# Matmuls on zeros in TensorE's gaps, and another order of transposes, in a fused convolution, attention and MoE kernel

## The edit

Three more places get matmuls on zeros: after the matmul of layer zero's group moments (3), after layer zero's last products (7), and after the transposes of the normalised x (2); the start gets 7 in place of 6. TURNS has five parts in place of six, in banks 7, 1, 2, 7, 1. On PE, relative matmuls of all pairs, the scores of the second set of heads and `others(3)` now stand ahead of the first transposes of probabilities. On VectorE, the relative parts of pairs 2 and 3 come ahead of the scores of heads 4 to 7, it copies parts 1, 2 and 4, and the reciprocal of the sums stands ahead of the last copy. On ScalarE the copy of v stands behind two exponentials, and it copies parts 0 and 3.

```diff
--- before.py
+++ after.py
@@ -34,7 +34,7 @@
 NEXT = OWN + 1
 PAIRS = HEADS // 2
 
-TURNS = ((0, 2), (2, 4), (4, 5), (5, 6), (6, 7), (7, 8))
+TURNS = ((0, 2), (2, 4), (4, 6), (6, 7), (7, 8))
 EXPERTS, FF = 8, 512
 FT = FF // P
 TILES = EXPERTS * FT
@@ -42,7 +42,7 @@
 SCALE = float(C) ** -0.5
 HIGHEST = 3.0e38
 H_BANKS, Y_BANKS, AHEAD = 3, 2, 2
-START_FILL, GROUP_FILL, SOFT0_FILL, NORM_FILL = 6, 1, 1, 7
+START_FILL, MOMENTS_FILL, GROUP_FILL, SOFT0_FILL, LN_FILL, XN_FILL, NORM_FILL = 7, 3, 1, 1, 7, 2, 7
 
 
 E_IDENT, E_GROUP, E_VEC = 0, 128, 256
@@ -202,7 +202,7 @@
         v1_ps = bank[0][:, 0:TT * C]
         qk_ps = [bank[3 + hd % IN_SET][:, 0:T] for hd in range(HEADS)]
 
-        s1T_ps = [bank[n][:, 0:(to - at) * T] for (at, to), n in zip(TURNS, (7, 7, 7, 1, 2, 3))]
+        s1T_ps = [bank[n][:, 0:(to - at) * T] for (at, to), n in zip(TURNS, (7, 1, 2, 7, 1))]
         o1T_ps, rsum1T_ps, ffn_ps = bank[0][:, 0:SETS * P], bank[7][:, 0:SETS * P], bank[6][:, 0:C]
         xmT_ps, logits_ps = bank[1][:, 0:P], bank[2][:, 0:EXPERTS]
         h_banks, y_banks = [3, 6, 7], [4, 5]
@@ -294,10 +294,6 @@
             for g in range(SETS):
                 act.wait_ge(k1_full, g + 1)
                 nc.scalar.activation(k1[:, g], k1_ps[g], ACT.Identity, bias=vec(V_BK1 + g)).then_inc(k1_ready[g], 1)
-            act.wait_ge(v1_full, 1)
-            act.wait_ge(v1_zeroed, 1)
-            nc.scalar.copy(v1[:, :, :, 0:DH], v1_ps.rearrange("p (m h d) -> p m h d", m=TT, h=HEADS)).then_inc(v1_ready, 1)
-
             def l1_exp(hd):
                 act.wait_ge(s1_ready, hd + 1)
                 nc.scalar.activation(s1[:, hd], s1[:, hd], ACT.Exp, bias=ntop1[:, hd:hd + 1], scale=-1.0,
@@ -308,10 +304,17 @@
                 act.wait_ge(s1T_full, n + 1)
                 nc.scalar.copy(s1T[:, at:to].rearrange("p h b t -> p (h b t)"), s1T_ps[n]).then_inc(s1T_ready[n], 1)
 
-            for hd in range(HEADS):
+            l1_exp(0)
+            l1_exp(1)
+            act.wait_ge(v1_full, 1)
+            act.wait_ge(v1_zeroed, 1)
+            nc.scalar.copy(v1[:, :, :, 0:DH], v1_ps.rearrange("p (m h d) -> p m h d", m=TT, h=HEADS)).then_inc(v1_ready, 1)
+            for hd in range(2, 5):
                 l1_exp(hd)
-                if hd in (3, 4):
-                    l1_turn(hd - 3)
+            l1_turn(0)
+            for hd in range(5, HEADS):
+                l1_exp(hd)
+            l1_turn(3)
             act.wait_ge(rsum1T_full, 1)
             nc.scalar.copy(rsum1T[:].rearrange("p g t -> p (g t)"), rsum1T_ps).then_inc(rsum1T_ready, 1)
 
@@ -466,16 +469,21 @@
                 dve.wait_ge(s1T_full, n + 1)
                 nc.vector.tensor_copy(s1T[:, at:to].rearrange("p h b t -> p (h b t)"), s1T_ps[n]).then_inc(s1T_ready[n], 1)
 
-            for pair in range(PAIRS):
+            for pair in range(2):
                 l1_relative(pair)
                 l1_scores(2 * pair)
                 l1_scores(2 * pair + 1)
-            for n in range(2, len(TURNS)):
-                l1_turn(n)
+            for pair in range(2, PAIRS):
+                l1_relative(pair)
+            for hd in range(IN_SET, HEADS):
+                l1_scores(hd)
+            l1_turn(1)
+            l1_turn(2)
             dve.wait_ge(p1_ready, HEADS)
             mark(nc.vector.reciprocal(rsum1[:], sum1[:]))
             settle()
             nc.vector.tensor_copy(rsum1_wide[:], rsum1[:].unsqueeze(2).to_broadcast([P, HEADS, ROWS])).then_inc(rsum1_ready, 1)
+            l1_turn(4)
             dve.wait_ge(rsum1T_ready, 1)
             dve.wait_ge(mix1_full, 1)
             nc.vector.tensor_tensor(o1T[:].rearrange("p g t -> p (g t)"), o1T_ps, rsum1T[:].rearrange("p g t -> p (g t)"),
@@ -559,6 +567,7 @@
 
             pe.wait_ge(moments0_ready, 1)
             mm(gn_ps, e_sb[:, E_GROUP:E_GROUP + P], moments0[:]).then_inc(gn_full, 1)
+            keep_clock(bank[0][:], MOMENTS_FILL)
 
             pe.wait_ge(w0_in, 16)
             mm(wvp_ps, w0(W_V), w0(W_P)).then_inc(wvp_full, 1)
@@ -613,6 +622,7 @@
                 last.then_inc(mix0_full, 1)
 
 
+            keep_clock(bank[0][:], LN_FILL)
             pe.wait_ge(a_in, 16)
 
             pe.wait_ge(x1_ready, TT)
@@ -620,6 +630,7 @@
                 pe.wait_ge(xn_ready, m + 1)
                 nc.tensor.transpose(xnT_ps[m], xn[:, m], ident).then_inc(xnT_full, 1)
 
+            keep_clock(bank[1][:], XN_FILL)
             pe.wait_ge(xnT_act, 1)
             pe.wait_ge(xnT_dve, 1)
             for g in range(SETS):
@@ -677,11 +688,9 @@
                 at, to = TURNS[n]
                 pe.wait_ge(p1_ready, to)
                 if n in (1, 2):
-                    pe.wait_ge(s1T_ready[n - 1], 1)
-                if n in (3, 4):
-                    pe.wait_ge(rel_ready, n)
-                if n == 5:
-                    pe.wait_ge(s1_ready, IN_SET + 1)
+                    pe.wait_ge(rel_ready, n + 2)
+                if n >= 3:
+                    pe.wait_ge(s1T_ready[n - 3], 1)
                 for hd in range(at, to):
                     for b in range(TT):
                         c = ((hd - at) * TT + b) * P
@@ -709,22 +718,20 @@
                 last = mm(v1_ps[:, m * C:(m + 1) * C], xnT[:, tile(m)], a_sb[:, A_V:A_V + C])
             last.then_inc(v1_full, 1)
             relative(2)
-            l1_turn(0)
             relative(3)
             l1_qk(1)
             others(2)
+            others(3)
+            l1_turn(0)
             l1_turn(1)
             pe.wait_ge(v1_ready, 1)
             l1_mix(0)
-            others(3)
+            l1_turn(2)
             l1_mix(1)
-            l1_turn(2)
             l1_turn(3)
             l1_mix(2)
             l1_turn(4)
             l1_mix(3)
-            l1_turn(5)
-            l1_mix(4)
 
             pe.wait_ge(rsum1_ready, 1)
             for g in range(SETS):
```

## The program it belongs to

```python
# layer 0: group norm, 1x1 convolutions, one head of attention over the image
hn = group_norm(x, gamma, beta)                      # 32 groups
q, k, v = conv1x1(hn, Wq, bq), conv1x1(hn, Wk, bk), conv1x1(hn, Wv, bv)
attn = softmax(einsum('bcm,bcn->bmn', q, k) * C ** -0.5, axis=2)
x = x + conv1x1(einsum('bcn,bmn->bcm', v, attn), Wp, bp)
t = to_tokens(x)                                     # (4, 256, 128)
# layer 1: 8 heads of 16, relative positions by a skew
xn = layernorm(layernorm(t)) * ln_g + ln_b
q, k, v = split(xn @ w_qkv + b_qkv)                  # by head
scores = (einsum('bhqd,bhkd->bhqk', q, k) + skew(einsum('bhqd,khd->bhqk', q, p))) / sqrt(128)
t = t + (softmax(scores) @ v) @ w_ffn + b_ffn
# MoE: 8 experts of 128 -> 512 -> 128, the best two of each token
n = layernorm(t)
t = t + sum(combine[:, e] * (gelu(n @ W1[e] + b1[e]) @ W2[e] + b2[e]) for e in range(8))
```

## Baseline

| | before |
|---|---|
| time, median of 3 runs | 67.52 us (67.49 to 67.53) |
| the profiled execution | 66.99 us |
| its span, slowest core | 65.2 us |
| PE, PEld busy | 55.0, 45.0 us |
| VectorE, ScalarE, GpSimd busy | 29.5, 23.4, 7.0 us |
| mean granted TensorE clock of the slowest core | 0.880 |
| share of PE in the chain that ended last | 43% |
| last products of layer zero on PE | from 12.90 us, 1.13 us |
| layer one's first queries and keys on PE | from 17.80 us, 2.05 us |
| first scores' matmuls of layer one (`l1_qk(0)`) | from 25.61 us, 1.24 us |
| `others(0)`, relative 1, `others(1)` | from 26.77 us, 3.06 us |
| granted clock by windows, 18 to 27 us; 27 to 29 us; 29 to 52 us | 0.50; 0.99; 1.00 |
| layer one's attention output scaled (`o1T`) | 42.52 us |
| MoE's first matmul | 46.32 us |

### One profiled run, no edit

The page is one execution under the profiler, slowest core; times in us unless marked ns, Lnnn a source line. Parts: engine busy times, 40 slices in busy tenths (PEclk is TensorE's granted clock), DMA queues, the critical chain, the costliest instruction groups (busy, mean ns, idle before and its releaser), DMA issues.

```text
span 65.2 us, 1041 instructions; the slowest of 8 cores (63.3 to 65.2 us)
## 1 busy us (share of the span) xinstructions
PE 55.0 (84%) x372; PEld 45.0 (69%) x372; DVE 29.5 (45%) x105; ACT 23.4 (36%) x74; POOL 7.0 (11%) x19
## 2 busy tenths in 40 slices
PE   2976999860499999999699989788799999999950
PEld 1335979740278888699578846362699999999940
DVE  1055229856420961377506754344157344313550
ACT  5230362700222020003934650281089743673300
POOL 6103000007100790000000000003000000000000
PEclk9999999999655555799999999999999988888886
DMA  0969999899999871000000000000000000000001
GB/s 0 176 110 300 286 314 292 271 312 294 313 343 342 332 281 50 0 5 0 0 0 0 0 0 10 0 0 0 0 5 0 0 0 0 10 0 0 0 0 40
DMA packets 1445, 6.66 MB, mean 102 GB/s; under 512 B 288, under 2 KB 672, under 8 KB 1184
## 3 DMA queue, kind: packets, MB, share of 16 engines
q1 hardware_dynamic: 1440, 6.59, 33.8%
HBM read 6.53 MB, written 0.07 MB: 101 GB/s over the span
## 4 chain that ended last, share of the span: by engine, by line
PE 43%; issue 33%; DMA 6%; DVE 6%; POOL 6%; SPq 1%; POOLq 1%; DVEq 0%
PE bank L534 41%; DMA w_sb<-in_w_l 6%; POOL aq L254 5%; POOL rstd L247 1%; DVE x L407 1%; POOLq L78 1%; DVE stats L412 1%; DVE xn L433 1%; PE bank L621 1%; DVE turned L446 1%; SPq L218 1%; DVE xnT L437 1%; SPq L217 1%; DVE xm L493 1%; DVE acc L528 1%
## 5 line engine op out<-in xcount | busy, mean ns | idle before, releaser
L328 ACT ACTIVATE h<-bank,m_sb 128x128 f32<-128x128 f32 x32 | 9.0, 379 | 7.4 <-PE bank L534 7.4
L534 PEld LDWEIGHTS bank<-b_sb,aq 128*128 128x128 f32 x64 | 8.7, 212 | 1.4 <-issue 1.2
L534 PE MATMUL bank<-xmT,w_sb 128*128 128x128 f32 x64 | 9.2, 294 | 0.5 <-DVE xmT L495 0.5
L534 PE MATMUL bank<-b_sb,aq 128*128 128x128 f32 x64 | 9.4, 299 | 0.0
L534 PE MATMUL bank<-w_sb,h 128*128 128x128 f32 x64 | 9.2, 300 | 0.0
L534 PEld LDWEIGHTS bank<-xmT,w_sb 128*128 128x128 f32 x64 | 8.4, 207 | 0.6 <-issue 0.6
L534 PEld LDWEIGHTS bank<-w_sb,h 128*128 128x128 f32 x64 | 8.7, 215 | 0.0
L534 PE MATMUL bank<-zeros 128*128 128x512 bf16 (+1 forms) x15 | 5.3, 489 | 1.2 <-DVE zeros L350 1.2
L528 DVE SCALAR_TENSOR_TENSOR acc<-bank,comb,acc 128x128 f32<-128x128 f32 x8 | 2.8, 351 | 7.6 <-PE bank L534 7.6
L461 DVE CUSTOM_DVE_ANT_0 s<-bank,s 128x256 f32<-128x256 f32 x8 | 3.3, 424 | 4.1 <-PE bank L534 4.0
L303 ACT ACTIVATE s<-s,ntop 128x256 f32<-128x256 f32 x8 | 4.0, 502 | 2.6 <-DVE ntop L461 2.6
(11 more groups left out here) (120 smaller groups left out, 66.5 us busy)
## 6 DMA issues: line engine op xcount, KB each, us to landing
w_sb<-in_w SPq DMA_DIRECT2D x2, 2048.0 KB, 17.9
b_sb<-in_l_pos SPq DMA_DIRECT2D x1, 897.0 KB, 7.4
b_sb<-in_b SPq DMA_DIRECT2D x1, 512.0 KB, 21.1
a_sb<-in_l_in SPq DMA_DIRECT2D x1, 320.0 KB, 8.6
w_sb<-in_w_l SPq DMA_DIRECT2D x1, 256.0 KB, 4.2
e_sb<-in_early SPq DMA_DIRECT2D x1, 142.0 KB, 3.1
x_sb<-in_x SPq DMA_DIRECT2D x1, 128.0 KB, 2.6
out<-acc SPq DMA_DIRECT2D x1, 64.0 KB, 1.6
```

The lines of the kernel that those rows point to most:

```text
L328: nc.scalar.activation(h[:, e, f], bank[h_banks[e % H_BANKS]][:, f * P:(f + 1) * P], ACT.Gelu_apprx_tanh, bias=m_sb[:, M_B1 + tile:M_B1 + ...
L534: return nc.tensor.matmul(dst, lhsT, rhs, start=start, stop=stop)
```

## A guess before measuring

The prediction took the kernel to be bound by TensorE where the change acts. Gains of 3.6 us (clock) and 0.7 us (order), less 0.3 us given back, made 4.0 us: 67.5 to 63.5 us, range 62.0 to 65.2 us.

## On the chip

Run time went down by 10.6%.

The change makes the kernel faster by 10.6%: the ratio of its time to that of the kernel before is 0.894, with a 95% interval of 0.890 to 0.899, from ten executions of each. In microseconds that is from a median of 67.4 to about 60.2 (67.37 times 0.894), 7.1 us less. The ratio leaves out executions over 1.5% above the fastest, in which one core, or two cores of one die, end late. The median of all ten of the changed kernel is 60.6 us, 6.8 us less than before. The profiled execution took 61.34 us, because its core 6 ends at 59.5 us and the other seven by 58.4 us.

What follows compares the result with a forecast made beforehand.

Steps and rivals of the forecast that it cites:

- the clock in layer one: Before the normalised x's transposes: seven matmuls on zeros fill PE's 2.17 us idle, keeping full clock in layer one; 3.6 us gained.
- the order: Layer one: four copies for five behind the last pairs, one single-head mix fewer, fewer waits before transposes; 0.7 us, an estimate.
- given back: In the MoE: with no slow stretch before it, the clock's reduction to 0.81 may start earlier; 0.3 us taken off.
- The concern that ScalarE's exponentials of heads 5 to 7 stand behind a copy: Layer one, on ScalarE: these exponentials now wait behind a copy, named as why the 0.7 us was only an estimate; no own size.
- The strongest way to the slower side: Clock 0.81 from 30 us, late transposes not overlapped, half-speed zeros delaying transposes 1 us: 68.4 us; slower given 0.04.

## Afterwards

### Why the prediction was wrong in size

The prediction was a faster kernel at 63.5 us, within 62.0 to 65.2 us; the direction held and the size did not, as the kernel takes 60.2 us. Its 4.0 us were the clock in layer one (3.6 us), the order (0.7 us) and 0.3 us given back.

**The clock in layer one: this term held, and it is the main cause of the gain.** It said that PE idles 2.17 us before the first transpose of the normalised x, that the clock falls to 0.50 about there and stays low until about 27 us, that seven matmuls on zeros fit in and keep it at full, and that this is worth 3.6 us. With those matmuls the granted clock was 1.00 throughout layer one, and from the first transpose to VectorE's first scores took 7.48 us on all cores where it had taken 11.13 to 11.55 us on seven of the eight, so 3.65 to 4.07 us. With these matmuls alone in the old kernel the time fell by 3.5 us (62.78 beside 66.26 us). The moment of the fall is not the gap itself on every core. On core 7 the clock was still 1.00 over 16.50 to 16.80 us and 0.53 over 16.80 to 17.10 us, 0.6 us after the first transpose; on core 0 it fell at 14.5 us, in the gap, and on core 5 at 18.5 us. The Trainium skill, page "TensorE: Matmul & The Clock Gate", says in its part on the HAM clock gate that the engine runs at 1.2 or 2.4 GHz by how busy it has been; the trace agrees: in the kernel before PE was busy for 2.23 of the 5.50 us from 12.5 to 18 us, in which the clock fell to 0.50, and after the change for 4.17 us of them, and the clock stayed at 1.00.

**The start: the term that was missing.** The prediction priced only the matmuls on zeros in layer one's gap and gave the seventh at the start and the three after the group moments nothing. They are worth 1.46 us: on one chip the changed kernel took 59.63 us, and 61.09 us with those put back. The engine begins at half speed: the seven matmuls on zeros at the start take 3.17 us, where seven of the same shape took 1.67 us later in the kernel. Whether it is at full speed by the products with hn (the normalised input) in layer zero differs from core to core. In the kernel before four of the eight profiled cores had it in time, and started the first transpose at 14.84 to 15.12 us, and four had not and started it at 16.11 to 17.21 us; the slowest core sets the time. The trace of before held this: the clock column printed 1.00 for the first microseconds, but the eight pieces with hn took 1.92 us on core 7 and 1.05 us on core 0. Rows of core 3 and then of core 6 of the kernel before:

```profile
6.65 0.39 PE L534 MATMUL bank<-w_sb,by_rows 128*128 128x128 f32 x2
6.87 0.39 PE L534 MATMUL bank<-e_sb,by_rows 128*128 128x128 f32 x2
...
7.31 1.05 PE L534 MATMUL bank<-hn,w_sb 128*128 128x128 f32 x8
```

```profile
6.53 0.63 PE L534 MATMUL bank<-w_sb,by_rows 128*128 128x128 f32 x2
6.96 0.64 PE L534 MATMUL bank<-e_sb,by_rows 128*128 128x128 f32 x2
...
7.81 1.66 PE L534 MATMUL bank<-hn,w_sb 128*128 128x128 f32 x8
```

The same two instructions start 0.22 us apart on core 3 and 0.43 us apart on core 6. The prediction went by the rows of core 7, itself a late one, and by the column. The new matmuls did not take the late cores away altogether: over all executions side by side, 7 spans of 56 were over 57.4 us, and 33 of 48 with the start put back. Those that stayed late in the profiles were the ones whose first data came late, by 0.37 to 2.02 us of waiting ahead of the first transposes of x.

**The order of layer one: right sign, a third of the size.** It was put at 0.7 us and is 1.96 us. From VectorE's first scores to the MoE's first matmul took 18.57 us on all cores before and 16.61 us after, and 16.61 us also with the new order alone, at no new matmul on zeros, where the time fell by 2.4 us (63.86 beside 66.26 us). The waits of PE, which the trace of before had, were not added up. These are three of its rows, in which the last bracket is the idle time before:

```profile
31.73 0.66 PE L688 MATMUL bank<-e_sb,s 128*128 128x128 f32 x4 [0.56 <-ACT s L303]
...
38.55 0.62 PE L534 MATMUL bank<-s1T,v 128*32 128x128 f32 x4 [0.30 <-DVE s1T L467]
...
41.42 0.44 PE L731 MATMUL bank<-e_sb,rsum_wide 128*128 128x128 f32 x2 [0.40 <-DVE rsum_wide L478]
```

That is 0.56 us before the first transposes, 0.30 us before the mix of head 4, and 0.40 us before the transposes of the sums, 1.26 us in all. After the change:

```profile
30.72 1.04 PE L697 MATMUL bank<-e_sb,s 128*128 128x128 f32 x8
...
32.09 0.63 PE L542 MATMUL bank<-s1T,v 128*32 128x128 f32 x8 [0.33 <-ACT s1T L305]
...
32.65 0.66 PE L697 MATMUL bank<-e_sb,s 128*128 128x128 f32 x4
...
33.80 0.44 PE L697 MATMUL bank<-e_sb,s 128*128 128x128 f32 x2
...
35.65 0.44 PE L738 MATMUL bank<-e_sb,rsum_wide 128*128 128x128 f32 x2
```

There one such wait is left, of 0.33 us before the first mix, so 0.93 us went with the waits. The part fewer is the second piece: with heads 4 and 5 split again in the changed kernel the stretch was 0.70 us longer. These two are not quite additive, as the old order transposed both of those heads together and split only their copies and mixes. What is left, about 0.3 us or more, was not traced to a cause. The concern that ScalarE's exponentials of heads 5 to 7 stand behind a copy came to nothing measurable in this stretch.

**The giving back in the MoE: none.** The prediction took 0.3 us off since the clock of 0.81 might start earlier. It started 5.6 us after the MoE's first matmul, as before (5.7 us), and the MoE took 16.55 us against 16.52 us. In the nine profiles taken later none of the 72 cores fell to 0.81 there, and the same stretch took 14.8 us.

**The sum.** 3.65 to 4.07 us from layer one's clock, 1.96 us from the order, 1.46 us from the start and none given back make 7.1 to 7.5 us, against 7.1 us measured. What took the result out of the range is two steps together: the start, which had no term, and the order, put at a third of its size. With the order at 1.96 us alone the forecast would have been 62.2 us, and with the start's 1.46 us alone 62.0 us, both still inside the range; with both it is 60.8 us.

The pieces do not simply add up, though. In the two later comparisons the whole change brought 6.1 and 6.3 us (66.22 to 60.12, and 65.91 to 59.63), and by themselves the matmuls around the transposes brought 3.5, the order 2.4 and the start's matmuls 1.46 us, 7.3 us in all. That the sum meets the 7.1 us of the first comparison is therefore in part luck. The traces show one way in which pieces overlap: in the kernel before, the core that was latest at the first transpose (17.21 us) had the shortest time at half speed and ended among the earliest, so a late start costs less there than once the clock stays at full. How much of the difference this makes was not tried.

The strongest way to the slower side, zeros that delay the transposes and a clock of 0.81 from 30 us on, did not happen: the fills ended 0.66 us ahead of the first transpose, and 0.81 came at 46.1 us. Of its 68.4 us only the 1 us of delay was given with a size.

### What to carry to other kernels

Look at the clock by the duration of equal pieces, at the beginning of the kernel above all, and on a quick and a slow core, before a clock column is believed. Where the slowest of eight cores sets the time, something that pulls most late cores back can be worth nearly as much as a shorter chain on all of them (here 1.46 us beside 1.96 us). And price a new order by adding up the engine's waits in the stretch, from the trace, and by the step from one part to the next, as a part of one head costs nearly as much as a part of two (0.93 against 1.15 us).

### What was not expected of the hardware

The granted clock of the records is 1.00 from the start on cores that run at half speed. This window is of core 6 of the kernel before:

```profile
core 6: us, PE busy (x) PEld busy (x) DVE busy (x) ACT busy (x) POOL busy (x), PEclk, DMA share, GB/s
...
6.00:8.00 2.00, 2.00 (x8) 1.81 (x9) 0.78 (x3) 0.53 (x2) 0.58 (x1) 1.00 0.94 321
```

It says 1.00, and in it the two products with `by_rows` start 0.43 us apart (6.53 and 6.96 us), against 0.22 us on core 3 with the same instructions (6.65 and 6.87 us).

Whether the clock is up in time differs from core to core and from execution to execution of one kernel. With the changed kernel's start put back to that of before, the cores of one execution lay between 56.0 and 59.5 us, and for the changed kernel two comparisons on one chip gave 0.917 (0.910 to 0.924) and 0.901 (0.893 to 0.908). The Trainium skill, page "TensorE: Matmul & The Clock Gate", in its part on the HAM clock gate, says that the number of slow matmuls at the start varies from run to run of the same kernel; this agrees.

The fall to 0.81 in the MoE was there on eight of eight profiled cores before, on six of eight after, and on none of the 72 cores profiled later. On core 0, which had not got it, the changed kernel's span was 56.4 us, and 57.7 to 58.0 us on cores that began alike and had it. Cores without it came in pairs: cores 0 and 1 in the profile, and 4 and 5 or 6 and 7 in other executions of the first comparison, at a mean clock of 1.00 beside 0.96 on the rest of the same die. The Trainium skill, page "TensorE: Matmul & The Clock Gate", in the same part, says that sustained dense matmuls on all cores should be counted at 13/16 of the clock; the first traces agree with 0.81, the later ones do not. What makes the difference was not tried.
